# Features of k behind the eviction of v and the second state sum in VectorE's order

### Which function is being tuned?

```
mod = silu(c) @ wmod                       # sa, ca, ga, sb, cb, gb
h = layernorm(x) * (1 + ca) + sa
q, k, v = h @ Wq.T + bq, h @ Wk.T + bk, h @ Wv.T + bv
g = sigmoid(h @ Wg.T + bg)
q, k = elu(rope(q)) + 1, elu(rope(k)) + 1
for each chunk of 64 tokens:               # per head
    S += k.T @ v;  Z += sum(k)
    out = g * (q @ S) / (q @ Z + 1e-6)
x = x + ga * (out @ Wo.T + bo)
h = layernorm(x) * (1 + cb) + sb
x = x + gb * moe(h)                        # 32 experts, top 4, capacity 64, and a shared expert
```

### What was edited?

In VectorE's step, `features(j, b, "k")` moves from just behind the rotated sum of k to behind the eviction of v and `running_state(j, b, 1)`. The rest of the change puts the pieces of the steps of all engines into functions of their own, in the order that they had; what they issue is the same.

```diff
                     if real(j, b, 0):
                         rotated(j, b, "k")
-                        features(j, b, "k")
                         v_evict(j, b)
                     if real(j, b, 1):
                         running_state(j, b, 1)
+                    if real(j, b, 0):
+                        features(j, b, "k")
                     if real(j, b, 2):
                         oT_low(j, b)
```

More of the change, by code:

```diff
@@ L335, in prepare, with load_x, store_rows @@
                             sp.dma_start(scr["gb"][:, bb, :], x2[bb][:]).then_inc(gb_out, 16)
+                def load_x(j, b):
+                    jn, bn = lag(j, b, -2)
+                    wait_tile(sp, xhat_done, j, b, 0)
+                    sp.dma_start(xin[bn], x_t[bn, jn]).then_inc(x_in[bn], 16)
+                def store_rows(j, b):
+                    jl, bl = lag(j, b, 3)
+                    wait_tile(sp, x2_done, j, b, 3)
+                    sp.sem_inc(waited_sp, 1)
+                    sp.dma_start(x2_tiles[bl, jl], x2[bl][:]).then_inc(x2_out[bl], 16)
+                    wait_tile(sp, h2_done, j, b, 3)
+                    sp.dma_start(scr["h2"][bl, jl][:, 0:D], h2[bl]).then_inc(h2_out[bl], 16)
@@ new lines, in load_xres, with store_h2T @@
+                def load_xres(j, b):
+                    jl, bl = lag(j, b, 1)
+                    wait_tile(sp, x2_done, j, b, 3)
+                    sp.dma_start(xres[bl][:], x_t[bl, jl]).then_inc(xres_in[bl], 16)
+                def store_h2T(j, b):
+                    jl, bl = lag(j, b, 3)
+                    wait_tile(sp, h2T_lo, j, b, 3)
+                    sp.dma_start(scr["h2T"][bl, jl], raw(h2T[:]).rearrange("p s c t -> p (s c t)"))\
+                      .then_inc(h2T_out, 16)
@@ L347, in step @@
-                        wait_tile(sp, h2_done, j, b, 3)
-                        sp.dma_start(scr["h2"][bl, jl][:, 0:D], h2[bl]).then_inc(h2_out[bl], 16)
+                        store_rows(j, b)
                     if real(j, b, 1):
-                        jl, bl = lag(j, b, 1)
-                        wait_tile(sp, x2_done, j, b, 3)
-                        sp.dma_start(xres[bl][:], x_t[bl, jl]).then_inc(xres_in[bl], 16)
+                        load_xres(j, b)
                     if real(j, b, 3):
-                        jl, bl = lag(j, b, 3)
@@ L407, in sine, with scaled_bias, root1, root2 @@
                                        ALU.mult).then_inc(rope_sin[n], 1)
+                def scaled_bias(j, b):
+                    jl, bl = lag(j, b, 2)
+                    pool.wait_ge(xres_in[bl], 16 * (jl + 1))
+                    pool.tensor_tensor(xres[bl][:], xres[bl][:], mod["gabo"][:, bl, :], ALU.add)\
+                        .then_inc(xg_done, 1)
+                def root1(j, b):
+                    jn, bn = lag(j, b, -2)
+                    wait_tile(pool, mv1_done, j, b, -2)
+                    pool.sem_inc(waited_pool, 1)
+                    pool.tensor_scalar(rs1[bn][:, 0:1], mv1[bn][:, 1:2], LN_EPS, None, ALU.add).then_inc(rs1_a, 1)
+                    wait_tile(pool, rs1_a, j, b, -2)
+                    pool.tensor_tensor(rs1[bn][:, 1:2], rs1[bn][:, 0:1], minus_half[:], ALU.pow)\
+                        .then_inc(rs1_done, 1)
+                def root2(j, b):
+                    jl, bl = lag(j, b, 2)
+                    wait_tile(pool, mv2_done, j, b, 2)
+                    pool.sem_inc(waited_pool, 1)
+                    pool.tensor_scalar(rs2[bl][:, 0:1], mv2[bl][:, 1:2], LN_EPS, None, ALU.add).then_inc(rs2_a, 1)
+                    wait_tile(pool, rs2_a, j, b, 2)
+                    pool.tensor_tensor(rs2[bl][:, 1:2], rs2[bl][:, 0:1], minus_half[:], ALU.pow)\
+                        .then_inc(rs2_done, 1)
                 def step(j, b):
@@ L414, in step @@
                     if real(j, b, 2):
[L415 to L418, removed]
+                        scaled_bias(j, b)
                     if real(j, b, 1):
@@ L421, in step @@
                     if real(j, b, -2):
[L422 to L428, removed]
+                        root1(j, b)
                     if real(j, b, 0):
@@ L431, in step @@
                     if real(j, b, 2):
[L432 to L438, removed]
+                        root2(j, b)
                 run_steps(pool, step)
@@ L462, in exponential, with h2T_high, oT_high, qT_copy @@
                     nc.scalar.activation(t1[:, qk[n]], t1[:, qk[n]], ACT.Exp, scale=-1.0).then_inc(exp_done[n], 1)
+                def h2T_high(j, b):
+                    jl, bl = lag(j, b, 3)
+                    wait_tile(act, h2T_mm, j, b, 3)
+                    if real(j, b, 4):
+                        act.wait_ge(h2T_out, 16 * (2 * j + b - 3))
+                        wait_tile(act, r_mm, j, b, 4)
+                    nc.scalar.copy(h2T[:, 0], bank[2][:].rearrange("p (c t) -> p c t", c=KC)).then_inc(h2T_hi, 1)
+                def oT_high(j, b):
+                    wait_tile(act, oT_mm, j, b, 2)
+                    wait_tile(act, o_mm, j, b, 3)
+                    nc.scalar.copy(oT[:, 0], bank[3][:].rearrange("p (c t) -> p c t", c=KC)).then_inc(oT_hi, 1)
+                def qT_copy(j, b):
+                    wait_tile(act, qT_mm, j, b, 1)
+                    wait_tile(act, n_mm, j, b, 2)
+                    nc.scalar.copy(qT[:], bank[3][:].rearrange("p (g t) -> p g t", g=NG)).then_inc(qT_done, 1)
+                def hT_high(j, b):
+                    jn, bn = lag(j, b, -1)
+                    wait_tile(act, hT_mm, j, b, -1)
+                    wait_tile(act, g_mm, j, b, 1)
+                    nc.scalar.copy(hT[bn][:, 0], bank[0][:].rearrange("p (c t) -> p c t", c=KC)).then_inc(hT_hi, 1)
+                def tanh(j, b):
+                    wait_tile(act, g_out, j, b)
+                    nc.scalar.activation(th[b][:], th[b][:], ACT.Tanh, scale=0.5).then_inc(tanh_done, 1)
                 def step(j, b):
                     if real(j, b, 3):
[L466 to L471, removed]
+                        h2T_high(j, b)
                     if real(j, b, 0):
@@ L484, in step @@
                     if real(j, b, -1):
[L485 to L488, removed]
+                        hT_high(j, b)
                     if real(j, b, 0):
-                        wait_tile(act, g_out, j, b)
-                        nc.scalar.activation(th[b][:], th[b][:], ACT.Tanh, scale=0.5).then_inc(tanh_done, 1)
+                        tanh(j, b)
                 def begin_ffn(part):
@@ L597, in features, with k_evict, h2T_low @@
                                                    ALU.max).then_inc(feat_done[n], 1)
+                def k_evict(j, b):
+                    wait_tile(dve, k_mm, j, b)
+                    wait_tile(dve, feat_done["k"], j, b, 1)
+                    nc.vector.tensor_tensor(y[:, D:2 * D], bank[0][:], bias_k[:], ALU.add).then_inc(k_out, 1)
+                def h2T_low(j, b):
+                    jl, bl = lag(j, b, 3)
+                    wait_tile(dve, h2T_hi, j, b, 3)
+                    nc.vector.tensor_tensor(h2T[:, 1], bank[2][:].rearrange("p (c t) -> p c t", c=KC),
+                                            raw(h2T[:, 0]), ALU.subtract).then_inc(h2T_lo, 1)
@@ new lines, in v_evict, with oT_low @@
+                def v_evict(j, b):
+                    wait_tile(dve, v_mm, j, b)
+                    wait_tile(dve, s_mm, j, b, 2, 2)
+                    nc.vector.tensor_tensor(v_buf[b][:, :, 0:P], bank[1][:].rearrange("p (g e) -> p g e", g=NG),
+                                            bias_v[:].rearrange("p (g e) -> p g e", g=NG), ALU.add)\
+                        .then_inc(v_out, 1)
+                def oT_low(j, b):
+                    wait_tile(dve, oT_hi, j, b, 2)
+                    nc.vector.tensor_tensor(oT[:, 1], bank[3][:].rearrange("p (c t) -> p c t", c=KC),
+                                            raw(oT[:, 0]), ALU.subtract).then_inc(oT_lo, 1)
@@ new lines, in logits_copy, with mean1 @@
+                def logits_copy(j, b):
+                    jl, bl = lag(j, b, 3)
+                    wait_tile(dve, r_mm, j, b, 3)
+                    nc.vector.tensor_copy(logits[:, bl * TPB + jl, :], psN[:, 1, 300:300 + RW]).then_inc(logits_done, 1)
+                def mean1(j, b):
+                    jn, bn = lag(j, b, -2)
+                    dve.wait_ge(x_in[bn], 16 * (jn + 1))
+                    nc.vector.bn_stats(st1[:], xin[bn]).then_inc(st1_done, 1)
+                    wait_tile(dve, st1_done, j, b, -2)
+                    dve.sem_inc(waited_dve, 1)
+                    nc.vector.bn_aggr(mv1[bn][:], st1[:]).then_inc(mv1_done, 1)
@@ new lines, in q_evict, with norm1 @@
+                def q_evict(j, b):
+                    wait_tile(dve, q_mm, j, b)
+                    wait_tile(dve, feat_done["q"], j, b, 1)
+                    nc.vector.tensor_tensor(y[:, 0:D], bank[0][:], bias_q[:], ALU.add).then_inc(q_out, 1)
+                def norm1(j, b):
+                    jn, bn = lag(j, b, -2)
```

(216 more changed lines are left out.)

92 lines of the change are left out of this document (11 added, 81 removed).

### Where does the old version spend its time?

One profiled execution on the slowest core, in us unless ns is written; L12 is line 12 of the kernel. 1 busy time (PEld: TensorE's weight loads), 2 busy tenths in 40 slices (PEclk: granted clock), 3 DMA queues, 4 the chain that ended last, 5 costly groups with the idle time before them and its releaser, 6 DMA issues.

```text
span 952.5 us, 12133 instructions
## 1 busy us (share of the span) xinstructions
PE 871.3 (91%) x4415; PEld 635.7 (67%) x4416; DVE 531.1 (56%) x893; ACT 202.0 (21%) x349; POOL 229.8 (24%) x221
## 2 busy tenths in 40 slices
PE   3578799999999999777999999999999999999996
PEld 1256677777777778656777576667576666666674
DVE  3867888898989887655662233122233222233357
ACT  2221222222222222214111222211222111121110
POOL 0112444443443444310001222221120221121110
PEclk9789999999999999878999999999999999999999
DMA  9800222111222111439327877786786885882574
GB/s 310 287 16 1 88 88 81 66 66 66 77 66 86 68 77 57 177 119 389 137 89 215 288 253 275 246 276 248 252 271 243 294 301 176 301 279 71 179 251 177
DMA packets 65132, 166.83 MB, mean 175 GB/s; under 512 B 12352, under 2 KB 12992, under 8 KB 64448
## 3 DMA queue, kind: packets, MB, share of 16 engines
q1 hardware_dynamic: 51328, 121.94, 36.4%
q10 hardware_dynamic: 8640, 31.46, 8.9%
q0 software_dynamic: 5120, 12.85, 5.7%
HBM read 140.25 MB, written 25.97 MB: 175 GB/s over the span
## 4 chain that ended last, share of the span: by engine, by line
PE 48%; DVE 4%; ACT 1%; issue 1%; DMA 1%; ACTq 0%; DVEq 0%
PE psum L99 34%; PE psum L1538 8%; PE psum L1558 5%; PE psum L1524 1%; DVE acc L1295 1%; DMA rows<-in_ws 1%; PE psum L1546 1%; DVE rows L1264 0%; ACT area L1170 0%; DVE area L1269 0%; DVE acc L1289 0%; DVE acc L1281 0%; DVE top_i L1334 0%; DVE wx_dn L1345 0%; DVE acc L1277 0%
## 5 line engine op out<-in xcount | busy, mean ns | idle before, releaser
L99 PE MATMUL psum<-area 128*128 128x512 f32 x1056 | 257.2, 399 | 9.3 <-DVE area L1269 7.4
L99 PEld LDWEIGHTS psum<-area 128*128 128x128 f32 x1056 | 197.8, 191 | 65.0 <-issue 24.4
L99 PE MATMUL psum<-area,hT 128*128 128x512 f32 x768 | 196.8, 405 | 16.5 <-DVE hT L683 15.6
L99 PEld LDWEIGHTS psum<-area,hT 128*128 128x128 f32 x768 | 141.1, 190 | 51.7 <-DVE hT L683 18.8
L99 PE MATMUL psum<-tokens,area 128*128 128x512 f32 x528 | 127.6, 395 | 1.2 <-DVE acc L1277 1.2
L1137 POOL DMA_INDIRECT x_scratch<-ye,row_of_slot x32 | 45.8, 1430 | 312.8 <-DVE ye L1311 219.0
L99 PEld LDWEIGHTS psum<-tokens,area 128*128 128x128 f32 x528 | 97.4, 188 | 25.9 <-issue 6.5
L1264 DVE TENSOR_TENSOR rows<-sil,psum 128x512 f32<-128x512 f32 x44 | 30.2, 687 | 132.5 <-PE psum L99 126.2
L1538 PE MATMUL psum<-wx_gu,xs 128*64 128x352 f32 x512 | 79.3, 462 | 0.0
L404 POOL TENSOR_TENSOR scratch<-scratch,sin_t 128x512 f32<-128x512 f32 x32 | 50.5, 1578 | 97.7 <-DVE scratch L603 95.9
L1538 PEld LDWEIGHTS psum<-wx_gu,xs 128*64 128x64 f32 x512 | 35.3, 137 | 39.7 <-issue 39.7
(11 more groups left out here) (146 smaller groups left out, 1009.5 us busy)
## 6 DMA issues: line engine op xcount, KB each, us to landing
wx_gu<-in_wg_x SPq DMA_DIRECT2D x32, 704.0 KB, 7.3
wx_gu<-in_wu_x SPq DMA_DIRECT2D x32, 704.0 KB, 9.4
wx_dn<-in_wd_x SPq DMA_DIRECT2D x32, 512.0 KB, 5.2
tokens<-h2T_scratch ACTq DMA_DIRECT2D x6, 2048.0 KB, 10.0
area<-h2T_scratch ACTq DMA_DIRECT2D x6, 2048.0 KB, 9.9
h2T_scratch<-h2T SPq DMA_DIRECT2D x16, 512.0 KB, 2.9
scratch<-in_wmod SPq DMA_DIRECT2D x6, 1024.0 KB, 5.6
wx_dn<-in_wd_x SPq DMA_DIRECT2D x32, 192.0 KB, 6.0
```

What stands on the lines that cost most here:

```text
L99: last = nc.tensor.matmul(out, l, r, start=start and n == 0, stop=stop and n == len(passes) - 1)
```

### How fast was the old version?

| | before |
|---|---|
| median of 3 runs | 957.53 us (956.47 to 957.54) |
| profiled execution: its time, its span | 954.27 us, 952.5 us |
| mean granted TensorE clock | 0.973 |
| busy over the span: PE, DVE, ACT, POOL | 871.3, 531.1, 202.0, 229.8 us |
| busy in 250 to 300 us: PE, DVE, ACT, POOL | 47.65, 44.74, 12.21, 22.50 us |

### What did the forecast say?

TensorE and VectorE taking turns was taken as the bound, q's projection capping the gain: 0.35 us a tile over 13 tiles is 4.5 us, less a little at the ends, 4.1 us, 957.5 to 953.4 us, range 950.8 to 956.6.

### Faster or slower?

New time over old: 0.9916, so faster.

| | before | after |
|---|---|---|
| median | 957.53 us (956.47 to 959.56, 4 runs) | 949.23 us (948.81 to 950.88, 4 runs) |
| profiled execution: its time, its span | 954.27 us, 952.5 us | 948.81 us, 946.9 us |
| busy in 250 to 300 us: PE, DVE, POOL | 47.65, 44.74, 22.50 us | 48.42, 45.72, 22.54 us |
| evictions of q, from the fourth to the fourteenth | 214.09 us | 209.87 us |

The ratio is 0.9916, 95% interval 0.9901 to 0.9932: 8.3 us faster by the medians, 6.5 to 9.5 us by the interval. The forecast was 4.1 us.

The account below looks back on a forecast made before the run.

Parts of the forecast that it names:

- The loop of the pipelined tiles: Attention tile: k to q 9.63 us, q's projection 3.05 us, its eviction, then VectorE's chain to the next k, 8.34 us.
- VectorE comes 1.4 us sooner: Ahead of q's eviction: filling the 1.46 us hole brings VectorE some 1.4 us sooner, but q is unfinished; the rest becomes waiting.
- 0.35 us a tile: At q's eviction: average gain, from 0.55 and 0.34 us available behind q's projection, less about 0.1 us.
- The 0.1 us that was taken off: Between q's projection and its eviction: estimated time from semaphore to start, about 0.1 us, subtracted from the available gain.
- 13 tiles gain: Attention tiles where k waits for VectorE's low half of hT: 13 of them gain 4.5 us together.
- the 0.4 us that were taken off: Tiles at the ends of the attention stage: a little off, 4.5 us down to 4.1 us.
- The masking of the second state half on GpSimd: At features of k: VectorE loses the race, its operation stretches over 1 us, time 957.8 us; same speed was given 0.18.

### Why the direction was right and the size was not

The main cause: VectorE sat idle 1.4 us in each tile ahead of the features of k, waiting for ScalarE's exponential, and the change puts the eviction of v and the second state sum there, so that VectorE evicts q earlier. In the second and third tile, before the pipeline is full, q's projection had long ended when VectorE came, TensorE was waiting for VectorE, and nearly the whole hole was gained (eviction of k to eviction of q 8.71 to 7.31 us and 9.26 to 8.07 us, 2.6 us in all). In the pipelined tiles the end of q's projection on TensorE caps the gain at 0.4 us a tile (ten tiles 214.09 to 209.87 us). Measured: 957.53 to 949.23 us.

Point by point:

- *The loop of the pipelined tiles is k to q on TensorE, q's projection, its eviction, VectorE's chain to hT, k again, and the eviction of q is where the change meets it.* Right, and shown by two runs: with one more VectorE operation of 0.66 us ahead of the eviction of q in ten tiles the kernel took 949.78 us (949.89 us without it), and with the same operation behind it 955.61 us. The Trainium skill, page Perfetto Trace Analysis, section Optimization Strategies, advises to optimize the engines that the idle matmul engine waits for; the two runs agree and add that the place in VectorE's order decides, for the operation was the same.
- *VectorE comes 1.4 us sooner and gives back most of it as a wait for TensorE.* Right: 0.9 to 1.0 us of new idle time stands ahead of the eviction of q. With only the eviction of v moved ahead, half of the hole stayed, and the ten tiles took 209.89 us, the same as with the whole change.
- *0.35 us a tile.* A little small: 0.42 us. The chain was right. The 0.1 us that was taken off for the time from the end of the projection to the start of the eviction is in no run; the changed kernel has 0.04 us there, by the end that the profile models.
- *13 tiles gain, those in which k waits for the low half of hT, and the tiles at the ends only take a little off.* This is the step that failed. The 13 waits are those behind the second to the fourteenth tile, so the second and third were counted at the 0.35 us of a full tile, 0.7 us together, where they gained 1.4 and 1.2 us; and the first tile, counted at nothing, has 0.6 us. The cap was read in the middle of the stage and carried to its start, where steps have fewer pieces for TensorE and its queue stands still for VectorE. The trace of before showed it: the transposition behind the eviction of q waited 7.4 us in two tiles, 5.56 us in the first and 1.85 us in the second. The other eleven tiles gained 4.5 us where 3.9 were counted, and nothing was lost at the end for the 0.4 us that were taken off. With the opening steps alone left in the old order the gain was 4.2 us by the ratio, with them alone in the new order 4.1 us.
- *The masking of the second state half on GpSimd might beat features of k and stretch them by over 1 us.* It came close and didn't happen: features of k start at 268.12 us and the masking at 268.24 us. No execution of features is longer than 0.694 us. It was the masking that stretched, to 1.76 us where it took at most 1.33 us before, and nothing waited for it. The Trainium skill, page GPSIMD Engine Reference, section Specifications, says that GpSimd shares its SBUF interfaces with VectorE and contends with VectorE instructions that have two SBUF inputs; this pair of rows agrees with it.

The sum by the traces is 0.6 us for the first tile, 1.4 + 1.2 + 0.3 us for the second to the fourth and 4.2 us for the ten behind them, 7.7 us; which lies within the interval of the timed 8.3 us (6.5 to 9.5); no run accounts for the other 0.6 us. The 0.6 us of the first tile don't show in the profiled pair, where it takes 20.90 us from k to k in both. There TensorE's wait for the eviction of q fell from 5.56 to 4.96 us, but the projection of g behind it took 5.08 us instead of 4.51 us, at a lower mean granted clock (0.56 and 0.64). Over all eight traces this projection took 4.4 to 5.3 us, with the old order (4.51 and 5.16 us) as with the new; why it varies is open. With its time taken off, the first tile takes 16.4 us from k to k in both kernels whose opening has the old order, and 15.8 us in the six that have at least the eviction of v ahead of the features there: 0.6 us.

The profiled pair differs by only 5.6 us in its spans: 7.7 us, less the 0.6 us of the longer projection, less 1.5 us by which the first eviction of k comes later, at 53.54 us where it came at 52.06 us, ahead of anything that the change touches. In the six other kernels it came between 53.0 and 55.1 us.

### What carries over to other kernels?

Filling an idle hole on an engine is worth, at each place, the distance to what caps it next, so work it out for every kind of step: the pipeline's opening has other caps than its middle, and four tiles there brought 3.5 of the 7.7 us that the traces account for. Where one engine waits for another only at one point of a loop, ask of each operation whether it lies ahead of that point or behind it; ahead of it 0.66 us was free by the traces, behind it the same operation cost 0.5 us a tile. List who waits for the operation that the change brings forward, over the whole kernel: two long waits of the neighbouring engine in that list were the part that was missed.

### What did the runs show of the hardware?

- Two engines that reach SBUF at nearly the same time: GpSimd's product of 128x528, started 0.12 us behind a VectorE operation with two SBUF operands, took 1.76 us instead of 1.31 us, and the VectorE operation its usual 0.69 us. In the changed kernel fifteen of the 32 executions of this product took 1.74 to 1.76 us and the others at most 1.33 us. The other way round, VectorE's rotated sum started at 265.11 us behind a GpSimd product that ran from 264.90 us, and took 1.66 us instead of 0.68. In both pairs the later of the two paid. VectorE's eviction of v, with one operand in PSUM, took 0.68 us in the midst of a GpSimd operation (266.17 to 267.91 us).
- The third tile's projection of q took 4.00 us in the trace of the changed kernel and 3.05 us before. Below are the rows of 97.5 to 104 us, the kernel before first and then the changed one: stretch, its length, busy time and number of instructions of PE, PEld, DVE, ACT and POOL, then the granted clock. TensorE had waited 2.26 or 2.27 us for the state just ahead in both, and yet the clock stayed at full speed in one and fell in part of the stretch to the lower level, 1.2 GHz, in the other (mean 0.74).

```profile
97.50:104.00 6.50, 4.27 (x25) 3.31 (x26) 4.69 (x8) 1.74 (x3) 4.12 (x4) 1.00 0.38 128
```

```profile
97.50:104.00 6.50, 6.08 (x29) 5.08 (x30) 5.76 (x10) 1.74 (x3) 5.54 (x6) 0.74 0.42 136
```

  There q's projection ended at 103.58 us and its eviction came at 103.62 us, so that this tile gained 1.2 and not 1.4 us. The projection took 3.8 to 4.2 us in all five kernels whose opening steps have the whole new order, and about 3.05 us in the kernel before and in the one with only v moved ahead; with the opening steps left old the clock stayed at 1.00 too. What lets it fall there was not tried.
